# A graph network kernel whose last stage reads back h0, spreads its dense tiles anew and shares the root of two norms

## The edit

Layer 1 writes its h0 tiles to device memory (256 KB each, from a ring of four), and the last stage loads them, so its `first` matmuls and the ScalarE operation on their result are gone. The remaining shift of x moves from VectorE to ScalarE. `second` runs two tiles ahead with two PSUM banks. The first norm of tile d-1 and the second norm of tile d-3 take one square root and one reciprocal together. Until step 60 a step carries one dense tile, from then on three, up to step 105. The order within a step is changed to match.

```diff
+                def store_dense(d, slot):
+                    w = 4 * rows_of(d)
+                    eng.wait_ge(d_relu, d + 3)
+                    eng.dma_start(at(h0_dense, d)[:, 0:w], h0d[:, slot, 0:w]).then_inc(h0d_stored[slot], 16)
+
...
+                        store_dense(g * J + j, j)
...
+                def relu_dense(d, slot, turn):
                     w = 4 * rows_of(d)
                     eng.wait_ge(d_h0, d - slot % 2 + 2)
+                    eng.wait_ge(h0d_stored[slot % 4], 16 * (2 * turn + slot // 4) + 16)
                     c = slot % 2 * 2 * P
                     eng.activation(h0d[:, slot % 4, 0:w].rearrange("p (k c) -> p k c", k=2), pH0[:, :, c:c + w // 2],
                                    ACT.Relu, bias=SH0D, scale=SC0).then_inc(d_relu, 1)
...
-                self.h0 = sb("dh0", [P, 4, GROUP])
-                self.h2 = sb("dh2", [P, 2, GROUP])
+                self.h0 = sb("dh0", [P, self.SLOTS, GROUP])
+                self.h2 = sb("dh2", [P, 4, GROUP])
...
+                self.sum, self.std, self.r = (sb(n, [P, 4, 2, J]) for n in ("dsum", "dstd", "dr"))
+                self.h0_loaded = ring("d_h0_loaded", self.SLOTS)
...
+                self.pH1 = psum("dH1", 2)
...
+            def load_h0(self, eng, d, slot):
+                w = 4 * self.rows_of(d)
+                eng.dma_start(self.h0[:, slot, 0:w], at(h0_dense, d)[:, 0:w]).then_inc(self.h0_loaded[slot], 16)
+
...
-            def first(self, eng, d, slot):
-                w = 2 * self.rows_of(d)
+            def second(self, eng, d, slot, turn):
+                w = 4 * self.rows_of(d)
+                eng.wait_ge(self.h0_loaded[slot], 16 * turn + 16)
+                eng.wait_ge(self.h2_ready, d + 1)
+                eng.matmul(self.pH1[:, slot % 2, 0:w], self.Wr1s[:], self.h0[:, slot, 0:w], start=True, stop=True)\
+                    .then_inc(self.second_done, 1)
+
+            def third(self, eng, d, slot):
+
+                p = self.rows_of(d)
                 eng.wait_ge(self.shifted, d + 1)
-                eng.wait_ge(self.h0_ready, d + 2)
-                bank = self.pH0
-                eng.matmul(bank[:, 0:w], W0_top[:], self.xT[:, slot, 0:w], start=True, stop=True)
-                eng.matmul(bank[:, w:2 * w], W0_bot[:], self.xT[:, slot, 0:w], start=True, stop=True)\
-                    .then_inc(self.first_done, 1)
-
-            def second(self, eng, d, slot):
-                w = 4 * self.rows_of(d)
-                eng.wait_ge(self.h0_ready, d + 3)
-                eng.wait_ge(self.h2_ready, d + 2)
-                eng.matmul(self.pH1[:, 0:w], self.Wr1s[:], self.h0[:, slot % 4, 0:w], start=True, stop=True)\
-                    .then_inc(self.second_done, 1)
-
-            def third(self, eng, d, slot):
...
-                if self.exists(d + 1):
-                    self.second(eng, d + 1, slot + 1)
                 if self.exists(d + 2):
-                    self.first(eng, d + 2, (slot + 2) % self.SLOTS)
+                    self.second(eng, d + 2, *later(slot, d // self.SLOTS, 2, self.SLOTS))
                 self.third(eng, d, slot)
...
-            def relu0(self, eng, d, slot):
-                w = 4 * self.rows_of(d)
-                eng.wait_ge(self.first_done, d + 1)
-                eng.activation(self.h0[:, slot % 4, 0:w], self.pH0[:, 0:w], ACT.Relu, bias=self.shift[:, 1:2], scale=SC0)\
-                    .then_inc(self.h0_ready, 1)
-
-            def squares(self, eng, d, slot, norm, rows, junk, sums):
+            def both(self, d):
+
+                first, second = self.exists(d - 1), self.exists(d - 3)
+                if first and second and self.rows_of(d - 1) == self.rows_of(d - 3):
+                    return [(P if self.rows_of(d - 1) == P else TAIL_P, 0, 2)]
+                return [(self.rows_of(d - 1), 0, 1)] * first + [(self.rows_of(d - 3), 1, 2)] * second
+
+            def squares(self, eng, d, norm, at_slot, rows, junk):
                 p = self.rows_of(d)
                 for q in range(J):
-                    ins = eng.activation(junk[0:p, slot % 2, q, :], rows[:, q, :], ACT.Square,
-                                         accum_out=sums[0:p, slot % 4, q:q + 1])
-                ins.then_inc(norm[0], 1)
-
-            def root(self, eng, d, slot, norm, sums, std):
-
-                p = self.rows_of(d)
-                eng.wait_ge(norm[0], d + 1)
-                eng.activation(std[0:p, slot % 4], sums[0:p, slot % 4], ACT.Sqrt, bias=eps_col[0:p], scale=1.0 / OUT)\
-                    .then_inc(norm[1], 1)
+                    ins = eng.activation(junk[0:p, d % 2, q, :], rows[:, q, :], ACT.Square,
+                                         accum_out=self.sum[0:p, at_slot, norm, q:q + 1])
+                ins.then_inc(self.squared[norm], 1)
+
+            def shift_rows(self, eng, d, slot, turn):
+                w = 2 * self.rows_of(d)
+                eng.wait_ge(self.loaded[slot], 16 * turn + 16)
+                rows = self.xT[:, slot, 0:w]
+                eng.activation(rows, rows, ACT.Identity, bias=self.shift[:, 0:1]).then_inc(self.shifted, 1)
...
 
                     if self.exists(d - 1 + self.SLOTS):
                         self.load(eng, d - 1 + self.SLOTS, (slot - 1) % self.SLOTS)
+                        self.load_h0(eng, d - 1 + self.SLOTS, (slot - 1) % self.SLOTS)
                     u = self.pU[0:p, s % self.BUF].rearrange("p (q f) -> p q f", q=J)[:, :, 0:OUT]
-                    self.squares(eng, d - 1, s, self.n1, u, self.sq1, self.sum1)
-                if self.exists(d + 2):
-                    self.relu0(eng, d + 2, slot + 2)
-                if self.exists(d - 1):
-                    self.root(eng, d - 1, slot + 3, self.n1, self.sum1, self.std1)
-                if self.exists(d - 2):
-                    p, s = self.rows_of(d - 2), slot + 2
-                    eng.wait_ge(self.y_done, d + 3)
-                    self.squares(eng, d - 2, s, self.n2, self.y[0:p, s % 4], self.sq2, self.sum2)
-                    self.root(eng, d - 2, s, self.n2, self.sum2, self.std2)
-
-            def shift_rows(self, eng, d, slot, turn):
-                w = 2 * self.rows_of(d)
-                eng.wait_ge(self.loaded[slot], 16 * turn + 16)
-                rows = self.xT[:, slot, 0:w]
-                eng.tensor_scalar(rows, rows, self.shift[:, 0:1], None, ALU.add).then_inc(self.shifted, 1)
+                    self.squares(eng, d - 1, 0, (d - 1) % 4, u, self.sq1)
+                if self.exists(d - 3):
+                    eng.wait_ge(self.y_done, d + 2)
+                    self.squares(eng, d - 3, 1, (d - 1) % 4, self.y[0:self.rows_of(d - 3), (d - 3) % 4], self.sq2)
+                for p, a, b in self.both(d):
+                    if a == 0:
+                        eng.wait_ge(self.squared[0], d)
+                    if b == 2:
+                        eng.wait_ge(self.squared[1], d - 2)
+                    ins = eng.activation(self.std[0:p, (d - 1) % 4, a:b, :], self.sum[0:p, (d - 1) % 4, a:b, :], ACT.Sqrt,
+                                         bias=eps_col[0:p], scale=1.0 / OUT)
+                if self.both(d):
+                    ins.then_inc(self.rooted, 1)
+                if self.exists(d + 4):
+                    self.shift_rows(eng, d + 4, *later(slot, d // self.SLOTS, 4, self.SLOTS))
...
                 eng.wait_ge(self.second_done, d + 1)
-                eng.scalar_tensor_tensor(self.h2[:, slot % 2, 0:w], self.pH1[:, 0:w], self.shift[:, 2:3],
-                                         self.h0[:, slot % 4, 0:w], ALU.max, ALU.add).then_inc(self.h2_ready, 1)
-
-            def first_norm(self, eng, d, slot):
+                eng.scalar_tensor_tensor(self.h2[:, slot % 4, 0:w], self.pH1[:, slot % 2, 0:w], self.shift[:, 2:3],
+                                         self.h0[:, slot % self.SLOTS, 0:w], ALU.max, ALU.add).then_inc(self.h2_ready, 1)
+
+            def inverses(self, eng, d):
+
+                for p, a, b in self.both(d):
+                    eng.wait_ge(self.rooted, d)
+                    ins = eng.reciprocal(self.r[0:p, (d - 1) % 4, a:b, :], self.std[0:p, (d - 1) % 4, a:b, :])
+                ins.then_inc(self.inverted, 1)
...
-                eng.wait_ge(self.n1[1], d + 1)
...
+                eng.wait_ge(self.inverted, d + 1)
...
+                    ins = eng.scalar_tensor_tensor(self.y[0:p, d % 4, q, :], self.pU[0:p, d % self.BUF, q * P + OUT:(q + 1) * P],
+                                                   self.r[0:p, d % 4, 0, q:q + 1], biasC_row[0:p], ALU.mult, ALU.add)
                 ins.then_inc(self.y_done, 1)
 
-            def second_norm(self, eng, d, slot, turn):
...
+                eng.wait_ge(self.inverted, d + 3)
...
+                eng.wait_ge(self.stored[d % 4], 16 * (d // 4) + 16)
                 if self.exists(d - 4):
                     eng.sem_inc(self.progress, 1)
-                eng.tensor_tensor(self.o[0:p, slot % 4], self.y[0:p, slot % 4],
```

(201 more changed lines are left out.)

1 line of the change is left out of this document (removed).

## The computation

```python
# block 1: three mean-aggregating layers, batch norms between them, and a residual
h = sage_conv(x, src, dst, Wl0, Wr0, b0)          # agg @ Wl.T + x @ Wr.T + b, 64 -> 128
h = relu(batchnorm(h, g0, be0)); res = h          # this is h0 below
h = sage_conv(h, src, dst, Wl1, Wr1, b1)          # 128 -> 128
h = relu(batchnorm(h, g1, be1)) + res             # h2 below
x = layernorm(x + sage_conv(h, src, dst, Wl2, Wr2, b2))   # 128 -> 64
# block 2: one message weight per relation (32), summed at each target, mean over in-degree
msg = x[src] @ rel_weight[edge_type]
x = layernorm(x + segment_sum(msg, dst) / max(deg, 1) + x @ self_weight + bias)
```

## Where the time went without the edit

| | |
|---|---|
| median of three runs | 2872.41 us (2871.0 to 2873.61) |
| the profiled execution: time, span | 2873.77 us, 2872.1 us |
| busy: PE, VectorE (DVE), ScalarE (ACT), GpSimd (POOL) | 2601.3, 1864.0, 1460.0, 1709.2 us |
| `third` on PE, whole stage: x rows (L1782), h2 rows (L1786) | 234.3 us, 238.4 us |
| layer 1: first and last `second` matmul of layer 1 (L1374) | 659.0 and 1137.2 us |
| last stage: first gather of rows (L2373), last scatter (L2397) | 1858.6 and 2861.7 us |

### Profiler output for the unedited kernel

How to read it: one execution, slowest core, us unless ns; L and a number is a source line. 1 busy time by engine, 2 the same in 40 slices (tenths; PEclk the granted TensorE clock), 3 DMA queues, 4 the chain that set the end, 5 groups by cost and what they waited for, 6 DMA issues and landing times. The chain is left out here.

```text
span 2872.1 us, 57806 instructions
## 1 busy us (share of the span) xinstructions
PE 2601.3 (91%) x15133; PEld 1973.0 (69%) x15133; DVE 1864.0 (65%) x6542; ACT 1460.0 (51%) x5646; POOL 1709.2 (60%) x1824
## 2 busy tenths in 40 slices
PE   2898999879999998999889999899999999999991
PEld 1786878774555554444368888677777778888891
DVE  2656555654555554333468888678888878888870
ACT  0111111115555554444334444389999997777730
POOL 0877757744434432777577777444444427777776
PEclk9999999999999999999989999899999999999955
DMA  4675858664555554768677777434444444443330
GB/s 149 182 220 149 220 152 219 185 172 142 162 165 155 160 166 126 204 211 233 194 221 233 228 233 229 151 93 117 114 115 114 113 96 117 119 119 107 100 96 21
DMA packets 488097, 452.58 MB, mean 158 GB/s; under 512 B 167578, under 2 KB 381561, under 8 KB 486931
## 3 DMA queue, kind: packets, MB, share of 16 engines
q1 hardware_dynamic: 316593, 287.04, 33.2%
q10 hardware_dynamic: 116448, 101.58, 11.6%
q0 software_dynamic: 54848, 61.56, 10.2%
HBM read 287.20 MB, written 163.96 MB: 157 GB/s over the span
## 5 line engine op out<-in xcount | busy, mean ns | idle before, releaser
L2373 POOL DMA_INDIRECT tail_A<-agg,tail_ue x228 | 218.6, 959 | 252.2 <-DMA tail_ue<-u_by_rel 186.5
L1349 POOL DMA_INDIRECT layer_Z<-agg,layer_idx x196 | 186.6, 952 | 276.2 <-DMA layer_Z<-x_src 227.5
L875 ACT ACTIVATE sums_xT<-sums_pRel,b_pair 128x256 f32<-128x256 f32 x196 | 92.6, 473 | 477.4 <-PE sums_pRel L939 461.1
L1474 DVE BATCH_NORM_STATS2 statD<-layer_pH 128x512 f32 (+1 forms) x196 | 136.6, 697 | 218.9 <-PE layer_pH L1374 218.9
L858 POOL DMA_INDIRECT sums_Z<-in_x,sums_dst_i x196 | 204.5, 1043 | 81.8 <-issue 61.4
L1786 PEld LDWEIGHTS tail_pU<-U_h,tail_dh 128*128 128x128 f32 x1568 | 236.7, 191 | 20.5
L2385 POOL DMA_INDIRECT tail_M<-msg_by_rel,rel_pos x196 | 188.0, 959 | 98.7 <-issue 57.3
L2030 POOL DMA_INDIRECT u_by_rel<-layer_ue,rel_pos x196 | 197.2, 1006 | 69.9 <-issue 62.3
L1786 PE MATMUL tail_pU<-U_h,tail_dh 128*128 128x128 f32 x1568 | 238.4, 275 | 0.0
L1782 PE MATMUL tail_pU<-U_x,tail_xT 128*128 128x256 f32 (+1 forms) x784 | 234.3, 381 | 0.0
L2397 POOL DMA_INDIRECT out<-tail_M,out_idx x196 | 196.7, 1004 | 62.5 <-issue 61.5
(11 more groups left out here) (377 smaller groups left out, 7146.6 us busy)
## 6 DMA issues: line engine op xcount, KB each, us to landing
layer_run_dst_tile<-dst_flat SPq DMA_DIRECT2D x98, 256.0 KB
h_dst<-bn_h SPq DMA_DIRECT2D x98, 256.0 KB
sums_xd<-in_x SPq DMA_DIRECT2D x195, 128.0 KB
xT_dense<-sums_xT ACTq DMA_DIRECT2D x195, 128.0 KB
layer_xT<-xT_dense SPq DMA_DIRECT2D x195, 128.0 KB
out<-tail_o SPq DMA_DIRECT2D x195, 128.0 KB
tail_xT<-xT_dense ACTq DMA_DIRECT2D x187, 128.0 KB
sums_run_dst_tile<-dst_flat SPq DMA_DIRECT2D x49, 256.0 KB
```

The lines of the kernel that those rows point to most:

```text
L1349: eng.indirect_dma_start(Z[:, slot, j, IN:P], None, agg0, bass.IndirectOffsetOnAxis(ap=idx[:, slot, j:j + 1], axis=0))\
L2373: eng.indirect_dma_start(A[:, slot, j, :], None, agg2, bass.IndirectOffsetOnAxis(ap=ue[:, slot, j, OUT:].bitcast(I32), axis=0))\
```

## A guess before measuring

TensorE was taken to bound the last stage, with GpSimd next in relation steps. From about 1868 us, 336 (relation) + 515 (sum) + 42 (bare steps) + 15 gives 2776, plus 12 for layer 1: 2788 us, range 2745 to 2845.

## Measured

The kernel now needs 3.3% less time.

The kernel takes 2777.42 us now (2773.47 to 2782.63) against 2871.7 us before in the same series: ratio 0.9671, 95% interval 0.9653 to 0.969. The profiled execution has a span of 2771.8 us where the one before had 2872.1, so 100.3 us are to be found.

| stretch | before us | after us | difference |
|---|---|---|---|
| start to first relation step | 1868.3 | 1864.8 | -3.5 |
| 56 relation steps | 457.4 | 298.6 | -158.8 |
| last relation step to first sum matmul | 46.9 | 34.9 | -12.0 |
| sum steps, first to last sum matmul | 433.8 | 551.1 | +117.3 |
| last sum matmul to the end | 65.7 | 22.4 | -43.3 |

The account below looks back on a forecast made before the run.

Parts of the forecast that it names:

- That TensorE was the limit, and what `first` cost: Last stage: TensorE sets the pace, busy 298.92 of 300 us; removing `first` saves 0.9 us of wall time per tile.
- That the relation step falls to 5.6 us, held by GpSimd's gathers: Last stage, one tile a step: GpSimd's four gathers with issue take 5.1 us, VectorE close behind; sixty steps are 336 us.
- That a sum step with three tiles takes 11.2 us: Last stage: 10.9 us from TensorE's work, with friction 11.2; 46 steps to step 105 are 515 us.
- That storing h0 costs layer 1 about 12 us: Layer 1: 51 MB more in 480 us, TensorE stays the limit with some waits on the ring of four; 12 us added.
- The sum of the two rates: Layer 1's transfers: 107 GB/s of stores on top of 157, taking the DMA share from 0.53 to about 0.9.
- The end: After the sum steps: seven bare steps at about 6 us, 42 in all, then 15 us; scatters no longer trail.
- the strongest case for a slower kernel: Layer 1 grows by 75 us and relation steps cost 84 us more: about 2935 us; chance of slower 0.07.
- the saturated transfers: Layer 1, in the slower case: the stores saturate the transfers and layer 1 grows by 75 us.
- the other half, relation steps tied by waits across engines: Last stage, in the slower case: relation steps only fall to 7 us, 84 us more.

## Afterwards

### Why the prediction came out right, and which of its steps did not

**The main cause.** The time fell by 94 us, from 2871.7 to 2777.42 us, because relation steps became shorter, 5.33 us instead of 8.17, by more (158.8 us in all) than the sum steps became longer (117.3 us), and because the scatters trail the last sum by less (22.4 us instead of 65.7). In the kernel before, GpSimd's gathers and scatters of messages followed the last relation step for 506 us with hardly a wait and set the end; now they begin at 2180 us instead of 2356, and the end waits for the sums. Both parts of the change are behind this. With everything but the new spread of dense tiles and TensorE's new order, so with h0 read back, the kernel took 2807.59 us (ratio 0.9784); with the new spread alone, in the old kernel and in its old order on TensorE, 2843.6 us (0.9903). The product, 0.969, is the whole change's 0.9671 within the intervals. Of the 94 us, 63 came with the first of these runs and 27 with the second (against 2870.24 us beside them): about two thirds belong to the removed work and what came with it, most of the rest to the spread. What came with it, the shared root, the shift on ScalarE and `second` two tiles ahead, was not measured apart from the reading of h0.

**That TensorE was the limit, and what `first` cost.** Right. The forecast put `first` at 0.9 us of TensorE's time a tile. With two tiles a step and `first` removed, a sum step took 8.36 us instead of 10.08 as long as TensorE was never idle, in the first six: 0.86 us a tile. (Later ones took 9.01 us, with ScalarE on the chain.) The same figures give 10.08 + 3.5 = 13.6 us for three tiles with `first` still in; measured were 13.56.

**That the relation step falls to 5.6 us, held by GpSimd's gathers.** The size was close: 298.6 us for 56 steps, 5.33 us each. The limit named was there: forecast were 5.1 us for four gathers with their issue, and in the last 15 or so steps the chain of waits is GpSimd's alone at 5.14 us; in 50 steps GpSimd idled for hardly more than the issue between gathers (67 of 70 us). With the new spread alone in the old kernel, where ScalarE has other work, the step was 5.28 us and its last part again GpSimd's at 5.19. What the forecast missed is a second limit of the same length: in the steps before, the chain of the changed kernel is ScalarE's, at 5.15 us. The profile of before had the sign of it, ScalarE busy 276 of 300 us; the forecast cites this and does not add up ScalarE's step. With two tiles in a step and h0 read back ScalarE alone set 7.07 us, which is why removing TensorE's work brought the relation step from 8.17 us only to 7.09 and not to the 6.4 for which TensorE was busy (317 of 350 us). One tile a step is what gets past that: GpSimd starts on the messages about 100 us earlier still (at 2180 us, not 2286), and its 510 us of gathers and scatters are no longer what the end waits for.

**That a sum step with three tiles takes 11.2 us.** Here the term was too small: 11.78 us on average over the 44 sum steps with tiles, 26 us in all, and 11.93 over the 43 that carry three. TensorE's own need was forecast nearly right (10.9 us; it is busy for 11.2 of the 11.93), but the 0.3 us for friction were not enough, since two loops across engines are longer than TensorE's work. One is at 11.95 us: ScalarE's squares and roots, VectorE's norms behind them, ScalarE's root of the edge rows behind those, and the issue of two loads a tile on ScalarE. The other is at 12.08 us: a dense tile's store, the load of the targets' tile issued behind it, VectorE's work, the next store. Taking a wait out of one of them did not shorten the step. With the root of the edge rows moved a tile later the kernel took 2818.48 us, as the step went by the second loop, at 13.1 us (VectorE waited for the load for 94.5 us in 400). With this load issued first it took 2769.08 us, not clearly different from the changed kernel, and the wait moved to ScalarE's root of the dense rows. What the step would be with both is open.

**That storing h0 costs layer 1 about 12 us.** It cost nothing: 478.4 us against 478.2, with the DMA share up from 0.53 to 0.85 and 267 GB/s where there were 157. The sum of the two rates had been forecast rightly; the share of engine time alone added no wait to a stage in which TensorE works 98.9% of the time. The Trainium skill, in "DMA: Bandwidth & Descriptors", section "Specifications", gives a limit of about 358 GB/s for a core's device memory; the 267 GB/s measured here lie below it, which agrees with that limit but does not test it.

**The end.** Forecast were seven steps without dense tiles of about 6 us each, 15 us behind them, and scatters that no longer trail. From the first step without tiles, at 2716.73 us, to the end it took 55.1 us where 42 + 15 = 57 had been forecast. The first two of these steps took 10.0 and 6.6 us, the next two 6.0 each, and there are 22.4 us between the last sum matmul and the end, where there were 65.7.

So the total, 2788 forecast and 2777.42 measured, is close partly because errors cancel: the sum steps cost 26 us more, while the first of them came 28 us sooner (at 2198.3 us, where 1868 + 336 + 2 x 11.2 = 2226 had been forecast) and the store's 12 us did not come. Of the strongest case for a slower kernel, the saturated transfers did not come about; the other half, relation steps tied by waits across engines, did not in the change itself but is real. The changed kernel with two tiles a step, TensorE's turned rows still first in it, had relation steps of 9.85 us and took 2972.12 us; the kernel before with the new spread and order, so with one tile whose h0 is made again, had 7.46 us and took 2971.79 us. Whether the whole change would be faster in the old order was not tried.

### What to carry to other kernels

Before work is taken off the busiest engine, add up the step of the second one as well: here ScalarE stood at 92% behind TensorE's 100%. With two tiles a step it set the new relation step, 7.07 us where TensorE was busy for 6.4, and with one it was as long as the limit that had been forecast, 5.15 us. Where two stages share a pipeline that fits anywhere, put less of it into the stage whose other limit is a serial engine with more work to follow (GpSimd's gathers), since that starts the rest earlier. An order within a step that does little harm with one tile (TensorE waited 1.4 us a step in the changed kernel) can close a loop through three engines with two (2.23 us in the step shown, and a lower clock after it): look in the chain of waits for an operation whose releaser goes back to the same engine one step ago. And where a step is longer than the work of its busiest engine, opening one loop across engines may only show the next: here two stood at 11.95 and 12.08 us.

### What the runs showed of the hardware

A 256 KB store from rows of 2 KB took a median of 3.7 us to land while the transfers ran at 267 GB/s, and TensorE's `second` matmuls of layer 1 beside it took 478.4 us as against 478.2 without the stores. Issuing a load on ScalarE's queue stood on the chain of a relation step with 0.14 us (128 KB) and 0.48 us (256 KB); the two issues were 0.62 of 5.15 us.

After 2.23 us of idleness TensorE was granted 0.64 of its clock over the next 4.74 us, and a `second` that takes 0.86 us at full clock took 1.66 us, near twice as long, while the last matmuls of the stretch were back at their full speed (two of `third` in 0.48 us, after 0.85): part of it ran at 1.2 GHz and part at 2.4. The Trainium skill, in "TensorE: Matmul & The Clock Gate", section "What's actually happening", names just these two levels; the pair of durations agrees. In the changed kernel TensorE was busy only 72% of the relation steps and was granted 0.95 of its clock over them.
